# Cross-attention and octonion FFN block: the first input transfers issued from two queues, the context split by partitions

**Profiler page.** One profiled execution on the slowest core, in us unless ns is written; L12 is line 12 of the kernel. 1 busy time (PEld: TensorE's weight loads), 2 busy tenths in 40 slices (PEclk: granted clock), 3 DMA queues, 4 the chain that ended last, 5 costly groups with the idle time before them and its releaser, 6 DMA issues.

```text
span 201.1 us, 3896 instructions; the slowest of 8 cores (197.4 to 201.1 us)
## 1 busy us (share of the span) xinstructions
PE 189.7 (94%) x1394; PEld 156.4 (78%) x1394; DVE 125.0 (62%) x225; ACT 124.1 (62%) x329; POOL 81.1 (40%) x110
## 2 busy tenths in 40 slices
PE   7599999988999999999999999999987999999993
PEld 6237777878898888979989889898975777788880
DVE  0053657399665299999897986768764446423321
ACT  2034736578699557647665959896968644633440
POOL 1130122153133022322818886794872850433321
PEclk9999999996999999999999999999999999999999
DMA  4998999990480019229209416107211000000101
GB/s 117 251 309 235 297 327 319 316 328 37 161 308 3 0 51 334 88 60 332 82 0 297 176 15 228 41 0 237 65 51 37 4 3 0 3 2 3 55 0 52
DMA packets 14051, 26.27 MB, mean 131 GB/s; under 512 B 1552, under 2 KB 8208, under 8 KB 13008
## 3 DMA queue, kind: packets, MB, share of 16 engines
q1 hardware_dynamic: 13792, 25.50, 39.8%
q10 hardware_dynamic: 144, 0.26, 0.5%
q0 software_dynamic: 96, 0.26, 0.3%
HBM read 24.24 MB, written 0.52 MB: 123 GB/s over the span
## 4 chain that ended last, share of the span: by engine, by line
PE 81%; DVE 6%; ACT 5%; DMA 3%; issue 2%; POOL 1%; POOLq 0%; DVEq 0%; ACTq 0%
PE ps L803 22%; PE ps L847 21%; PE ps L928 8%; PE ps L792 7%; PE ps L781 7%; PE ps L814 5%; PE ps L939 4%; PE ps L836 4%; DMA m_gu<-in_wqkv 3%; PE ps L824 2%; ACT by_sin L481 1%; ACT m_gu L465 1%; DVE wq_lo L587 1%; PE ps L857 1%; DVE wq_lo L611 1%
## 5 line engine op out<-in xcount | busy, mean ns | idle before, releaser
L364 POOL TENSOR_TENSOR q_rot<-by_cos,by_sin 128x512 f32<-128x512 f32 x16 | 20.5, 1284 | 35.6 <-DVE by_sin L582 35.6
L481 ACT ACTIVATE by_sin<-ps 64x512 f32<-64x512 f32 x32 | 18.9, 592 | 12.2 <-PE ps L803 11.8
L375 POOL TENSOR_SCALAR m_gu<-tern,signs 128x176 f16<-128x176 f16 x32 | 25.7, 822 | 0.0
L928 PEld LDWEIGHTS ps<-c_t,m_gu 128*128 128x128 f16 x352 | 21.2, 98 | 5.1 <-ACT by_cos L553 0.6
L445 ACT ACTIVATE probs<-ps,neg_max 128x64 f32<-128x64 f32 x64 | 19.2, 315 | 9.0 <-DVE neg_max L606 9.0
L369 POOL TENSOR_TENSOR probs<-probs,row_inv 128x256 f32<-128x256 f32 x16 | 9.8, 614 | 34.5 <-DVE row_inv L623 34.5
L847 PE MATMUL ps<-wo_hi,o_hi 128*128 128x512 f32 x56 | 23.7, 423 | 0.0
L928 PE MATMUL ps<-c_t,m_gu 128*128 128x128 f16 x352 | 22.9, 219 | 0.3 <-ACT by_cos L553 0.3
L803 PE MATMUL ps<-xr_hi,wq_hi 128*128 128x256 f32 x128 | 22.4, 298 | 0.5 <-DVE by_cos L578 0.5
L587 DVE TENSOR_TENSOR wq_lo<-raw,wq_hi 128x1024 fp32r<-128x1024 f32 x16 | 21.7, 1355 | 1.7 <-ACT wq_hi L475 1.5
L847 PE MATMUL ps<-wo_hi,o_lo 128*128 128x512 f32 x56 | 22.0, 393 | 0.0
(11 more groups left out here) (113 smaller groups left out, 375.6 us busy)
## 6 DMA issues: line engine op xcount, KB each, us to landing
raw<-in_wqkv SPq DMA_DIRECT2D x7, 1280.0 KB, 10.0
wo<-in_wo SPq DMA_DIRECT2D x8, 1024.0 KB, 6.9
m_gu<-in_wqkv SPq DMA_DIRECT2D x8, 256.0 KB, 8.7
raw<-in_wqkv SPq DMA_DIRECT2D x2, 512.0 KB, 7.8
h_hi<-in_w_gu SPq DMA_DIRECT2D x1, 704.0 KB, 14.5
h_lo<-in_w_gu SPq DMA_DIRECT2D x1, 704.0 KB, 16.1
raw<-tern_d SPq DMA_DIRECT2D x32, 22.0 KB, 2.3
acc<-in_x SPq DMA_DIRECT2D x1, 512.0 KB, 7.6
```

Of the source, the lines that this page charges most:

```text
L364: pool.tensor_tensor(q_rot[n % Q_BUFS][:, :, :, :].rearrange("p b h q -> p h b q"), by_sequence(by_cos[n % 2][:, :, :]), by_sequence(by_si ...
L375: pool.tensor_scalar(m_gu[:, w, kt, :, k, :], tern[w][:, (2 * kt) ^ k, :, :], signs[:, kt * OCT + k:kt * OCT + k + 1], 1.0, ALU.mult, ALU. ...
L481: ins = act.activation(by_sin[n % 2][b:b + 64], q_ps[a:a + 64], ACT.Copy, scale=Q_SCALE)
L928: ins = pe.matmul(gu_ps[m % GU_RING][w], m_gu[:, w, k, c, :, :].rearrange("p a d -> p (a d)"), part[:, k, at], start=(k == 0 and part is x ...
```

**Old kernel.**

| what | us |
|---|---|
| measured, median of 3 (lowest, highest) | 202.81 (202.1, 203.24) |
| the profiled execution, device time | 202.93 |
| its span on its slowest core (core 2); all cores | 201.1; 197.4 to 201.1 |
| TensorE busy in that span | 189.7 (94%) |
| VectorE busy | 125.0 (62%) |
| ScalarE busy | 124.1 (62%) |
| GpSimd busy | 81.1 (40%) |
| share of the chain that ended last: TensorE, transfers | 81%, 3% |

**Reference program.**

```python
def block(x, ctx, pos, mask, Wq, Wk, Wv, Wo, w_gate, w_up, w_down):   # x, ctx: (32, 64, 512)
    q = rope(layernorm(x) @ Wq)          # 32 heads of 128
    k = rope(ctx @ Wk)                   # 8 key/value heads of 128
    v = ctx @ Wv
    s = q @ k.T / sqrt(128)              # per batch and head, 64 x 64
    s = where(mask == 0, -1e9, s)
    x = x + (softmax(s) @ v) @ Wo
    h = silu(oct_linear(ln(x), ternary(w_gate))) * oct_linear(ln(x), ternary(w_up))
    return x + oct_linear(h, ternary(w_down))
```

**Patch.** ScalarE's queue now issues four transfers: the context's partitions 64 to 127 (all four k), the positions, `x`, and the key weights of group 0. SyncE's queue issues the context's partitions 0 to 63, then the four value weights in a row, then the rest in the old order. The context is cut by partitions and no longer by k, so that each partition's part is one run of 4 KB and no longer 2 KB, and the first value matmul waits for both halves of the context. Bytes and arithmetic are the same.

```diff
-        ctx_in = [sem(f"ctx_in{k}") for k in range(2)]
+        ctx_in, wk_in, pair_in = sem("ctx_in"), sem("wk_in"), sem("pair_in")
...
-            load_v(0, 0)
-            sp.dma_start(c_t[:, 2:4, :], ctx_t[:, 2:4, :]).then_inc(ctx_in[1], 16)
-            load_v(0, 1)
-            sp.dma_start(pos_raw[:, :], pos).then_inc(pos_in, 16)
-            sp.dma_start(acc[:, :, :], x.rearrange("(i p) e -> p i e", p=P)).then_inc(x_in, 16)
-            for k in range(2, KT):
-                load_v(0, k)
-            for part, landed in ((slice(0, HEAD_DIM), wk_in), (slice(HEAD_DIM, 3 * HEAD_DIM), pair_in)):
-                sp.dma_start(raw[0][:, :, part], wqkv[0][:, :, part]).then_inc(landed, 16)
+            sp.dma_start(c_t[0:64, :, :], ctx_t[0:64, :, :]).then_inc(ctx_in, 16)
+            for k in range(KT):
+                load_v(0, k)
+            sp.dma_start(raw[0][:, :, HEAD_DIM:3 * HEAD_DIM], wqkv[0][:, :, HEAD_DIM:3 * HEAD_DIM]).then_inc(pair_in, 16)
             load_v(1, 0)
...
-            act.dma_start(c_t[:, 0:2, :], ctx_t[:, 0:2, :]).then_inc(ctx_in[0], 16)
+            act.dma_start(c_t[64:P, :, :], ctx_t[64:P, :, :]).then_inc(ctx_in, 16)
+            act.dma_start(pos_raw[:, :], pos).then_inc(pos_in, 16)
+            act.dma_start(acc[:, :, :], x.rearrange("(i p) e -> p i e", p=P)).then_inc(x_in, 16)
+            act.dma_start(raw[0][:, :, 0:HEAD_DIM], wqkv[0][:, :, 0:HEAD_DIM]).then_inc(wk_in, 16)
...
-                    if h == 0 and k % 2 == 0:
-                        pe.wait_ge(ctx_in[k // 2], 16)
+                    if h == k == 0:
+                        pe.wait_ge(ctx_in, 32)
                     pe.wait_ge(wv_in[h][k], 16)
```

More of the change, by code:

```diff
@@ L202, in build @@
         pos_in, x_in, signs_in_sem, mask_in = sem("pos_in"), sem("x_in"), sem("signs_in"), sem("mask_in")
-        ctx_in = [sem(f"ctx_in{k}") for k in range(2)]
         wv_in = [[sem(f"wv_in{h}_{k}") for k in range(KT)] for h in range(2)]
-        wk_in, pair_in = sem("wk_in"), sem("pair_in")
+        ctx_in, wk_in, pair_in = sem("ctx_in"), sem("wk_in"), sem("pair_in")
         raw_in = [sem(f"raw_in{i}") for i in range(RAW_BUFS)]
```

**Outcome.** Change in run time: +0.61%.

The changed kernel took 203.89 us (median of 37 runs), the kernel before 203.24 us (37 runs too). The ratio of the two is 1.0061, 95% interval 1.0045 to 1.0077: slower by 0.6%, about 1.2 us.

A forecast was written before the change was run, and what follows sets the result against it. The prediction took the landing of what the first value matmul waits for as the bound in the first 17 us: 202.8 + 0.8 us, less a little later slack, gives 203.4 us, range 202.3 to 204.6.

The forecast's parts named there:

- The forecast time, 203.4 us: Whole kernel: 202.8 + 0.8 us less a little later slack; chances 0.18 faster, 0.42 within 0.5%, 0.40 slower.
- The first value matmul starts later: Kernel start: needing 768 KB, with weights second in their queue, delays the first matmul 0.6 to 1.0 us, to about 7.8 us.
- The sum: Kernel start: 256 KB more in front, at 232 to 242 GB/s, costs about 1.1 us before anything is taken off.
- Nothing downstream absorbs a later start: After the first value matmul: TensorE's chain runs on in order, so the whole delay is carried on.
- The later weights have 2 to 3 us per k in hand and open no new gaps: First value projection, after its first weights: later value weights have 2 to 3 us to spare per k, so no new stops.
- The strongest case for faster: Kernel start: if short runs bound transfers, 4 KB runs land context and weights by about 6.4 us; kernel 202.2 us; faster 0.18.
- A little slack later in the kernel: Later in the kernel: a little slack takes the sum of 202.8 + 0.8 us down to 203.4 us.
- The earlier landing of the key weights and of x does not matter: Kernel start: nobody waits for the key weights, and x is turned only when the values are done, at 17.0 us.

**Why the forecast was right in its number and wrong in part of its reasons.**

The main cause of the loss is the second queue. Issued by ScalarE beside SyncE's queue, the 512 KB of `x` take the transfer engines from the value weights that TensorE needs next. The weights of k = 1 landed at 10.8 us on the mean of the cores, before at 8.4 us, and the first value projection ended 1.8 us later (17.45 for 15.65 us). With positions, `x` and key weights put back into SyncE's queue and all else left as changed, it ended at 15.8 us and the ratio to the kernel before was 1.0004 (0.9964 to 1.0043); with these three moved to ScalarE's queue and nothing else changed, the weights of k = 1 landed at 10.9 us, it ended at 17.3 us and the kernel was slower at 1.0085 (1.0051 to 1.0119). The change as a whole measured 1.0061 (1.0045 to 1.0077). That it was `x` and hardly the key weights follows from the bytes: from 2 to 10 us ScalarE's queue moved 0.27 + 0.44 = 0.71 MB on core 1, less than its half of the context and `x` (0.26 + 0.52 MB), which stand ahead of the key weights. A run with `x` moved by itself was not made.

The 1.8 us are, on the mean of the cores, a start 1.67 us later, 0.45 us less of stops behind it (1.19 us before, 0.74 us after), and 0.57 us more for the matmuls themselves (8.60 and 9.17 us), which start 0.85 us apart at half the clock and 0.43 us apart at full clock. That last term is read from one execution of each kernel, and the cores of one execution differ in it by 2.5 to 3.2 us, so its size is not shown. With the three transfers back in SyncE's queue the start came 0.6 us earlier, and stops and matmuls took 0.6 and 0.4 us less.

Point by point:

- *The forecast time, 203.4 us, 0.6 us over the 202.8 us measured before, most likely slower or unchanged.* The direction held. Measured was a loss of 0.61%, which is 1.2 us, twice the forecast difference. That 203.89 us lies near the forecast is partly luck: on the mean of the cores the start was forecast too early, and the stops that absorb part of it and the late weights were both left out, which partly cancels.
- *The first value matmul starts later, because it needs 768 KB and its weights stand second: 0.6 to 1.0 us.* Right in direction; as a size too small for the mean of the cores, 5.87 to 7.53 us or 1.7 us, and too large for core 2, from whose rows the forecast was made: 7.05 to 7.53 us. The sum took 256 KB at 232 to 242 GB/s; from 5 to 7 us the slowest core (core 1) moved 178 to 201 GB/s after the change.
- *Nothing downstream absorbs a later start.* This step was wrong. With only the wait for both halves of the context added, the first matmul started 1.2 us later, the projection ended 0.3 us later, and the ratio was 1.001 (0.9984 to 1.0036). Six of the eight cores had stops of 0.2 to 1.6 us behind their first matmul in the kernel before; a later start fills them. The forecast read core 2, one of the two that had none. But only 1.2 us of stops were there to fill: with the context cut by partitions and nothing else changed but the wait, the start came 1.6 us later and the projection ended 1.0 us later.
- *The later weights have 2 to 3 us per k in hand and open no new gaps.* This is the step that hid the main cause. On core 2 before, the weights of k = 1, 2 and 3 had landed 2.1, 1.9 and 1.6 us before their first matmul; on the six cores with stops some of them had nothing in hand. The forecast counted `x` beside the first weights and not beside k = 1 and 2. With the second queue alone all eight cores stopped for k = 1, by 0.6 to 3.8 us.
- *The strongest case for faster: transfers bound by their short runs, so that runs of 4 KB bring context and weights home by 6.4 us.* The context at the head of both queues was complete sooner (5.9 us, before 6.8 us, on the mean of the cores), but the weights behind it did not come by 6.4 us: the first matmul started between 6.6 and 8.4 us. Cut the same way but with SyncE's half left behind the first weights, the context made the kernel slower: the first matmul at 7.5 us, ratio 1.0048 (1.0015 to 1.008); with the wait for both halves alone, and no cut, it was 7.0 us. So the cut pays nothing by itself.
- *A little slack later in the kernel, 0.2 us.* No row gave this term. The first queries started 1.6 us later and the mean span grew by 1.15 us, so some 0.5 us came back.
- *The earlier landing of the key weights and of x does not matter.* Nobody gained by it, and `x` did not land earlier at all: at 11.8 us on the mean of the cores, before at 10.6 us.

The losses do not add up. The second queue alone costs 1.0085, the cut alone 1.0048, the whole change 1.0061, and their intervals overlap. A late start fills stops that late weights would have made. So where the context is cut and the first weights lead SyncE's queue, the second queue cost nothing that the times resolve: ratio 1.0042 with it, 1.0048 without. The second queue is the main cause for the change as it was made, in which the context leads both queues: there the ratio fell from 1.0061 to 1.0004 without it, though the two intervals (1.0045 to 1.0077 and 0.9964 to 1.0043) lie close together.

The Trainium skill's page "DMA: Bandwidth & Descriptors" says under "Issuing engines are not separate DMA queues" that transfers run on the same 16 DMA engines and interleave whichever engine issued them, and that issuing from several engines saves only the sequencer's time. This case's trace agrees: with `x` in the second queue core 1 moved 0.73 MB from 6 to 10 us, with two queues, and 0.94 MB before, with one. Under "Queues, rings and completion order" the same page says that each engine takes turns between the queues it has work for, packet by packet. The rows show both queues moving bytes in the same 4 us, but not the turns themselves, and the division was uneven: 286 packets and 0.44 MB for ScalarE's queue, 585 packets and 0.29 MB for SyncE's.

**What to carry to other kernels.**

Where TensorE waits for transfers at the start of a kernel, one queue in the order of need is a schedule. A second queue beside it can break that order, even if each queue is in good order by itself: here the weights needed next came 2.4 us later. Put into it only what is needed as early as what runs beside it. And before a start time is carried to the end, look at all cores: a delay up to the stops that follow it anyway (1.2 us on the mean here) is mostly absorbed, one beyond them is not, and the slowest core, which had no stop, did not show this.

**What the runs showed of the hardware that was not expected.**

- In two kernels the queue with the longer runs took the larger part of the bytes: `x` in runs of 2 KB moved 0.44 to 0.54 MB from 6 to 10 us on core 1, the value weights in runs of 512 bytes 0.25 to 0.29 MB.
- The total fell as well: 182 to 199 GB/s with two queues at work in those 4 us, 235 GB/s before and 270 GB/s with context first and `x` in the old queue. Why it falls stays open.
- A later start of the first projection also met a lower clock. In the first 20 us of the kernel before, the granted clock fell on no core once it had risen. In the changed kernel it fell to half, 1.2 GHz, on four of the eight cores, between 8.2 and 8.8 us; TensorE had done nothing from the end of the warm-up matmuls at 4.8 us to its start at 7.5 to 8.4 us. Core 4 stood idle from 4.8 to 7.4 us, had a stop of 1.3 us before 10.6 us, and kept its full clock, so neither the idle time nor a stop decides it alone. Stretches of the changed kernel on core 5 (us, then busy us of TensorE, its weight loads, VectorE, ScalarE and GpSimd, then the granted clock, the DMA share and GB/s):

```profile
8.00:10.00 2.00, 2.00 (x4) 0.41 (x3) 0.01 (x1) 0.00 (x0) 1.43 (x2) 0.70 0.73 129
10.00:12.00 2.00, 0.46 (x1) 0.00 (x0) 0.00 (x0) 0.00 (x0) 0.67 (x1) 0.50 1.05 322
12.00:14.00 2.00, 1.89 (x3) 0.86 (x4) 1.53 (x4) 0.09 (x1) 0.00 (x0) 0.50 1.11 318
14.00:16.00 2.00, 2.00 (x4) 0.83 (x3) 1.17 (x3) 1.70 (x3) 0.00 (x0) 0.59 1.01 302
16.00:18.00 2.00, 2.00 (x6) 0.95 (x5) 0.00 (x0) 0.00 (x0) 0.00 (x0) 1.00 1.04 326
```

  The granted clock is at half from 10 to 14 us, around the stop before 12.1 us, and full, 2.4 GHz, only from 16 us. This core turned `x` last of all, at 19.1 us. The same core in the kernel before:

```profile
10.00:12.00 2.00, 1.40 (x4) 0.33 (x2) 0.64 (x3) 0.00 (x0) 1.22 (x2) 1.00 0.99 303
12.00:14.00 2.00, 1.51 (x4) 0.68 (x4) 1.57 (x6) 0.83 (x2) 0.88 (x1) 1.00 1.02 323
```

- The clock column is not always the pace. On core 2 of the kernel before it says 1.00 in both stretches below, but the value matmuls started 0.85 us apart up to 12.3 us and 0.43 us apart from 13.0 us on. The trace of this core has no record of the clock ahead of one at 12.8 us, which says full.

```profile
7.00:10.00 3.00, 2.95 (x4) 1.43 (x5) 0.50 (x3) 0.00 (x0) 0.47 (x1) 1.00 0.93 260
13.00:16.00 3.00, 3.00 (x9) 1.33 (x8) 0.55 (x2) 0.81 (x2) 0.00 (x0) 1.00 0.91 294
```
